# Storing a kernel's output tile by two transfers from two engines

## The edit

`O` is stored by two transfers: SyncE issues rows 0 to 63, ScalarE rows 64 to 127, each once the last step of phase 3 is done. Both add 16 to the same semaphore, and both engines wait until it stands at 32. ScalarE's issue and wait stand between its phase 3 and its redo part. VectorE's wait in its redo part is raised to 32 too.

```diff
             sp.wait_ge(signals[3]["step_done0"], PLAN3.counts[0]["step"])
-            sp.dma_start(t["out"], tok["O"][:, 0, :]).then_inc(out_stored, 16)
-            sp.wait_ge(out_stored, 16)
+            sp.dma_start(t["out"][0:P // 2], tok["O"][0:P // 2, 0, :]).then_inc(out_stored, 16)
+            sp.wait_ge(out_stored, 2 * 16)
...
             with dve.If(loaded_verdict != 0):
-                dve.wait_ge(out_stored, 16)
+                dve.wait_ge(out_stored, 2 * 16)
...
             scalar_phase(act, 3, PLAN3, signals[3], need)
+            act.wait_ge(signals[3]["step_done0"], PLAN3.counts[0]["step"])
+            act.dma_start(t["out"][P // 2:P], tok["O"][P // 2:P, 0, :]).then_inc(out_stored, 16)
+            act.wait_ge(out_stored, 2 * 16)
             scalar_redo(act, need)
```

## What the kernel has to compute

```python
x = _L0_xattn_ref(x, ctx_1024, ...)          # self and cross attention, 16 heads, feed-forward
x = _L1_xattn_ref(x, ctx_1024, mask, bias, ...)
x = _L2_xattn_ref(x, ctx_1024, ...)          # cross attention, and the recurrence:
#   def step(s, u_t):
#       s = jax.nn.silu(s @ A.T) + u_t
#       return (s, s)
x = _L3_xattn_ref(x, ctx_1024, ...)          # ends with:
#   h = jax.nn.gelu(target @ W1 + bf1, approximate=False)
#   x = h @ W2 + bf2
#   return layer_norm(x + target, g3, b3, 1e-06)
return x
```

## Where the time went without the edit

| what | before |
|---|---|
| measured time, median of 3 | 208.25 us |
| profiled execution, span of the slowest core (core 2) | 206.1 us |
| spans of all 8 cores | 204.7 to 206.1 us |
| granted TensorE clock, mean of each core | 0.995 to 0.997 |
| busy: TensorE matmul / ScalarE / VectorE | 172.9 / 147.8 / 143.9 us |
| last norm's output instruction (VectorE, writes `O`) | starts at 202.62 us, 0.35 us |
| issue of the store (SyncE) | 203.00 us, 0.35 us |

### Profiler output for the unedited kernel

How to read it: one execution, slowest core, us unless ns; L and a number is a source line. 1 busy time by engine, 2 the same in 40 slices (tenths; PEclk the granted TensorE clock), 3 DMA queues, 4 the chain that set the end, 5 groups by cost and what they waited for, 6 DMA issues and landing times.

```text
span 206.1 us, 5452 instructions; the slowest of 8 cores (204.7 to 206.1 us)
## 1 busy us (share of the span) xinstructions
PE 172.9 (84%) x1889; PEld 120.9 (59%) x1889; DVE 143.9 (70%) x639; ACT 147.8 (72%) x527; POOL 17.1 (8%) x44
## 2 busy tenths in 40 slices
PE   7898789878987979899999876797799999878870
PEld 3466556456656656667665554464399767446640
DVE  0376897779997897869679878896440598467332
ACT  2169995069999897999998732787279599249920
POOL 8000101000111001000000222101100000100011
PEclk9999999999999999999999999999999999999998
DMA  6999999999400000000000000000000000000000
GB/s 95 239 349 231 281 157 312 343 337 353 199 5 0 0 2 3 3 0 5 0 5 0 3 0 0 2 3 2 0 3 0 3 0 3 2 0 5 0 0 24
DMA packets 3487, 15.29 MB, mean 74 GB/s; under 512 B 640, under 2 KB 2176, under 8 KB 2560
## 3 DMA queue, kind: packets, MB, share of 16 engines
q1 hardware_dynamic: 3456, 14.90, 24.9%
HBM read 14.83 MB, written 0.07 MB: 72 GB/s over the span
## 4 chain that ended last, share of the span: by engine, by line
PE 42%; ACT 23%; DVE 20%; issue 12%; POOL 2%; POOLq 0%; DVEq 0%; ACTq 0%
ACT probs L1262 16%; PE turned L970 9%; PE scores L951 8%; PE chain_ps L1012 5%; PE mixed L990 5%; DVE probs L1359 4%; ACT probs_t L1274 4%; PE turned L895 2%; PE scores L1012 2%; PE scores L1145 2%; PE turned L1147 2%; DVE stats L1385 2%; PE scores L936 2%; DVE X L1414 1%; DVE moments L1389 1%
## 5 line engine op out<-in xcount | busy, mean ns | idle before, releaser
L1262 ACT ACTIVATE probs<-probs,minus_max 128x256 f32<-128x256 f32 (+1 forms) x176 | 85.5, 490 | 19.4 <-DVE minus_max L1359 19.3
L970 PE MATMUL turned<-ident_in,probs 128*128 128x128 f32 x336 | 49.0, 279 | 5.7 <-ACT probs L1262 3.8
L970 PEld LDWEIGHTS turned<-ident_in,probs 128*128 128x128 f32 x336 | 36.2, 141 | 16.6 <-issue 10.9
L1274 ACT ACTIVATE probs_t<-turned 128x512 f32<-128x512 f32 (+1 forms) x62 | 33.8, 561 | 1.5 <-PE turned L970 1.4
L1262 ACT ACTIVATION_READ_ACCUMULATOR probs<-probs,minus_max 128x1 f32 x176 | 33.7, 192 | 0.0
L1359 DVE CUSTOM_DVE_ANT_0 probs<-scores,bias 128x256 f32<-128x256 f32 x64 | 23.3, 420 | 5.0 <-PE scores L951 5.0
L885 POOL TENSOR_TENSOR rstd<-moments,minus_half 128x1 f32<-128x1 f32 x21 | 11.6, 552 | 168.3 <-DVE moments L1389 168.3
L895 PE MATMUL turned<-filler 128*128 128x384 bf16 x89 | 21.4, 352 | 1.2 <-POOL filler L859 1.2
L1370 DVE COPY probs_t<-turned 128x512 f32<-128x512 f32 (+1 forms) x26 | 17.6, 677 | 2.6 <-PE turned L970 2.4
L1359 DVE CUSTOM_DVE_ANT_0 probs<-scores,zeros 128x256 f32<-128x256 f32 x48 | 17.7, 420 | 1.9 <-PE scores L951 1.9
L1359 DVE DVE_READ_ACCUMULATOR2_ANT minus_max<- 128x1 f32 x176 | 14.6, 83 | 0.0
(11 more groups left out here) (229 smaller groups left out, 263.9 us busy)
## 6 DMA issues: line engine op xcount, KB each, us to landing
bias<-in_bias SPq DMA_DIRECT2D x4, 2048.0 KB, 32.1
w_l<-in_w_l SPq DMA_DIRECT2D x2, 1024.0 KB, 15.0
rows<-in_rows SPq DMA_DIRECT2D x1, 1728.0 KB, 16.2
rows<-in_rows SPq DMA_DIRECT2D x1, 448.0 KB, 6.2
w_l<-in_w_l SPq DMA_DIRECT2D x1, 384.0 KB, 15.4
w_l<-in_early SPq DMA_DIRECT2D x1, 320.0 KB, 5.3
w_l<-in_early SPq DMA_DIRECT2D x1, 192.0 KB, 4.8
w<-in_w SPq DMA_DIRECT2D x1, 192.0 KB, 16.4
```

What stands on the lines that cost most here:

```text
L970: last = pe.transpose(turned[:, half, q * S + c * P:q * S + (c + 1) * P], probs[gi % 2][:, 2 * half + q, c * P:(c + 1) * P], ident[:, :])
L1262: last = act.activation(out, out, ACT.Exp, bias=minus_max_of(a, s, m, slice(pos, pos + 1)), scale=-1.0, accum_out=sums[s][:, head(a, m, po ...
L1274: act.activation(kept_part(probs_t[gi % 2][:, part * 512:(part + 1) * 512], a, s), kept_part(turned[:, part, :], a, s), ACT.Copy).then_inc ...
```

## On the chip

The kernel now needs 1.4% more time.

| | before | after |
|---|---|---|
| measured time, median | 208.36 us (4 runs, 207.64 to 209.26) | 210.72 us (4 runs, 210.36 to 212.18) |
| ratio to before | | 1.0138, 95% interval 1.0105 to 1.0171 |
| span of the profiled execution, slowest core | 206.1 us (core 2) | 209.0 us (core 6) |
| start of the last norm instruction, same core | 202.62 us | 202.79 us |
| busy: TensorE matmul / ScalarE / VectorE | 172.9 / 147.8 / 143.9 us | 173.0 / 147.8 / 143.8 us |

The kernel became 1.4% slower by the ratio. The medians themselves differ by 2.4 us, or 1.1%, which lies inside the interval. The busy times and the start of the last norm instruction (in the median of the eight cores 202.3 us before and 202.4 us after) show that next to nothing moved up to that instruction; the difference lies behind it. The time from its start to the end of the span is called the tail from here on.

A forecast was written before the change was run, and what follows sets the result against it. ScalarE's load, branch and jump behind the landing were to bound the end: 205.3 us landed, 205.9 after the branch, 208.3 drained, 208.5 with closing events in place of 206.1. Forecast 210.6 us, between 209.5 and 211.6.

The forecast's parts named there:

- The store was not the last to arrive, so halving it is worth nothing: Closing rendezvous: VectorE, drained at 205.9 us, arrives after the store, which frees SyncE at 205.4; halving gains nothing at the end.
- some 0.5 us of the store's time could still be gained: Output store at the end: only about 0.5 us could be gained, even if the store shrank to nothing beyond that.
- Both halves land 0.1 us earlier than the whole: Output store: halving brings landing 0.1 to 0.3 us nearer; both halves landed at about 205.3 us, against SyncE's 205.4 before.
- the sum: End of ScalarE: landing 205.3, load and branch to 205.9, drain 208.3, span end near 208.5 us; 2.4 us more.
- Load 0.47 and branch 0.05 us: ScalarE's verdict load and branch, now behind the landing, bring it from about 205.3 to 205.9 us.
- 2.5 us from branch to drain, for code that must be fetched: ScalarE's jump over its redo part: 2.5 us, now behind the landing, bringing its drain to about 208.3 us.
- the dearer case: ScalarE's jump over its redo part could cost as much as VectorE's 3.3 us, for 211.5 us.
- The way that was named to an unchanged time: ScalarE's 2.5 us are not fetched code; load and branch end at 205.9, time 208.3 us; within 0.5%: chance 0.12.

## Looking back

### Why the prediction was right, and where its sizes were off

The main cause: the change made ScalarE wait for the last norm and for the landing of the output before it loads the verdict (the number that decides about the redo part) and jumps over its redo part. So the jump over unexecuted code, some 2.5 us that used to be hidden, became the end of the kernel. With the wait for the landing alone added to the kernel before, and ScalarE's program brought to the same length as in the changed kernel, the time was 211.22 us, 1.0136 of before; the whole change gave 210.72 us, 1.0138. With the whole change kept but ScalarE's unexecuted redo part cut out, so that the branch jumps over almost nothing, it was 208.36 us, 0.9995 of before (0.9964 to 1.0027). Either wait is enough: with the split kept and only the wait for the landing taken off ScalarE (again at the same program length), so that the issue of its half, which waits for the norm, still stood ahead of the jump, the time was 210.62 us.

Point by point:

- *The store was not the last to arrive, so halving it is worth nothing.* Right. Before, SyncE left its wait at 205.4 us and VectorE, which jumps over its own redo part after the last norm, drained at 205.9. The prediction's remark that some 0.5 us of the store's time could still be gained reads these rows wrongly: those 0.5 us are by how much the store was ahead, so a shorter store gains nothing. With the split in place and the long jump gone, the time was that of before, with no hidden gain.
- *Both halves land 0.1 us earlier than the whole.* This step failed, though it cost the sum nothing. The issues took 0.53 and 0.56 us where one whole took 0.35, and ScalarE's half landed 2.1 to 2.5 us after its issue, where the whole took 2.0 to 2.4. SyncE left its wait 2.6 us after the start of the last norm instruction instead of 2.4 (medians of the cores); the sum had put 205.3 - 202.62 = 2.7 us. The Trainium skill, "DMA: Bandwidth & Descriptors", section "Rules for kernel authors", says of two transfers to disjoint partition halves that one shouldn't bother, since they share the same engines; these landings agree with it.
- *Load 0.47 and branch 0.05 us.* Right: 0.48 and 0.05.
- *2.5 us from branch to drain, for code that must be fetched.* Right in mechanism and nearly in size: 2.5 us on the slowest core, 2.5 to 2.8 on all, and never VectorE's 3.3 us, which was allowed for as the dearer case. With the unexecuted code taken away it was 0.2 us. The way that was named to an unchanged time, that the 2.5 us have nothing to do with code to be fetched and would be over by then, is falsified by that. The Trainium skill, "Runtime: NRT & Kernel Launch", section "Instruction fetch mechanics", states that code is brought in sequentially in blocks and that a taken branch to a target outside the blocks at hand has to wait for a fetch; the trace agrees: two packets of code in the last 3 us of the changed kernel, and none between branch and drain where the unexecuted code was cut out.
- *The sum, 2.4 us more.* Hit by the medians of the time (210.72 - 208.36 = 2.4 us), somewhat low by the finer measures. The tail is the time from the start of the last norm instruction to the end of the span. Its median over the cores grew from 3.1 to 6.1 us, by 3.0 us; the ratio makes 2.9 us (2.2 to 3.6) of 208.36. The predicted tail itself, 208.5 - 202.62 = 5.9 us, was only 0.2 us short, by the jump: 2.7 us in the median where 2.5 were put. The larger part lies in what was subtracted: the end before was read from the slowest core alone, whose VectorE needed 3.3 us from its branch to its drain and whose store took 2.4 us to land, where the other seven show 2.8 to 3.0 us and 2.0 to 2.2 us; its tail of 3.5 us was 0.4 us above the median. That the measured 210.72 us came within 0.2 us of the predicted 210.6 is therefore in part luck; the interval of the ratio holds the predicted 2.4 us.

### What to carry to other kernels

At the end of a program, list for each engine when it arrives, not only the engine that does the last visible work, and look at what still follows a wait before it is put on another engine: a long jump over unexecuted code is work too. Give the wait to an engine with nothing behind it, as SyncE in the kernel before. Moving the jump ahead of the store was no remedy here: with ScalarE's jump first and its store behind it the kernel took 210.85 us, since the issue of the store then took over 2 us. A small output tile that lands in 2.0 to 2.4 us wasn't made faster by two engines. When an experiment adds or drops an instruction ahead of the end, compare it with a kernel of the same program length on that engine, or pad the part that isn't run, before its time is read as that of the edit.

### What the runs showed of the hardware that was not expected

- One unexecuted instruction was worth 1.5 to 1.7 us of the tail. The kernel before with ScalarE's wait for the landing added had a tail of 7.9 us with 967 instructions on ScalarE and of 6.2 us with 968 (212.87 and 211.22 us); the split kernel without that wait had 7.0 and 5.5 us (212.53 and 210.62 us). The times of each pair are from different chips, and their ratios to before differ by only 1.2 us, with intervals that overlap; the tails and the last events decide. In both kernels of 967, ScalarE's last event came 2.1 us behind the other engines' on the slowest core, with a packet of code in between; in both of 968 it came with them. That the edge of a block of code lies there is inferred from this pair of pairs; the trace doesn't show the edge itself.
- A load of one number into ScalarE's sequencer took 0.46 to 0.48 us alone and 0.79 to 0.94 us right behind its issue of a store, with both stores in flight. The jump behind it took 3.0 to 3.9 us instead of 2.5 to 2.8. On the two cores where it took 3.9 us a packet of code behind the branch was under way for over 1.0 us; on the three where it took 3.0 to 3.1 us the first packet took 0.3 us.
- A store issued by ScalarE took 0.56 us ahead of the long jump and 2.0 to 2.4 us right behind it. The cause is open; a shift by four instructions didn't change it.
